# Picking one of eight experts on VectorE: predicated copies over four tiles in place of masked products and strided sums

## Chip, cores and metric

One Trainium2 chip, one core of it. The metric is the device time of one launch in microseconds, lower is better.

## What is computed

A small language-model tower on 8 sequences of 1024 tokens, width 64. The output is the residual stream after five stages:

```
h = tanh(concat(emb1[x // 128], emb2[x % 128]) @ W.T + b)
h = h + softmax(LN(h) LN(h)^T / 8) LN(h)
h = h + ffn8(LN(h))        # one of 8 experts, chosen by argmax
h = h + ssm(LN(h))         # silu, 5-tap convolution, recurrent scan, projection
h = h + moe64(LN(h))       # the two best of 64 experts
```

The change concerns the third line:

```
H = gelu(x @ W1 + b1)                      # 64 -> 256
probs = softmax(H @ Wg + bg); assign = argmax(probs)
for e in range(8):
    y = H @ Wd[e] + bd[e]                  # 256 -> 64
    out = out + where(assign == e, probs[:, e] * y, 0)
```

## The kernel before

Each sequence is a unit of work: T = 8 tiles of 128 tokens (tokens on the partitions, 64 values of `h` for each). All engines run their own instruction stream; semaphores order them. There are eight units with a front (embedding, attention, 8-expert layer) and, one unit behind, a back (state-space stage and router logits). Units 1 to 6 run in a loop of two (`looped`, with `DVE_MAIN` counted steps of VectorE for each turn). After unit 6, `route(0)` works out where the tokens of the first four sequences go; units 7 and 8 (the latter only a back) and `route(1)` follow, and then the 64-expert layer on TensorE with gathers by GpSimd.

The 8-expert layer computes all eight experts' outputs. For each tile, `expert_layer` on TensorE multiplies the hidden layer by `ffn_wd` (L766) into one PSUM bank `wide[t % 4]`, 512 columns that are 8 experts times 64. There are four such banks for eight tiles, so tile t from 4 on waits for the count `d_done` that VectorE raises when a bank is read. The first scores of the next unit's attention (`scores`, L710 and L712) use the same four banks and wait for the same count. `d_ready` tells VectorE that a tile's bank is full.

On VectorE, `expert_gate` makes `gate[:, 2]`, which is 1.0 at the first greatest logit and 0.0 elsewhere, `gate1[:, 3]`, which is one over the softmax sum (the chosen expert's probability), and `selp`, their product. `select` takes four tiles at a call. For a tile, `product` (L1072) multiplies the bank by `selp` into the SBUF buffer `dtmp`, and `total` (L1076) sums over the eight experts with a stride of 64 into `acc`. `add_experts` adds `acc` to `h` (L1089) and then the expert's bias from PSUM (L1091).

The order on VectorE in one unit is: back's layernorm and split, `context` (L1040 to L1043, the attention's result, first half), `top_two` in every other unit, `convolution`, `context` (second half), `scan`, layernorm and split for the 8-expert layer, `add_ssm` with the router's layernorm and split, `one_hot` for the next unit, `logits`, `expert_gate`, `select` of tiles 0 to 3, `first_rows` of the next unit (layernorm from L998, split, copies L1030 and L1032), `select` of tiles 4 to 7, `add_experts`.

The order on TensorE around it is: hidden layer, gate logits (L750) with tile 0's expert product and the back's router in between, the expert products of tiles 1 to 3, the next unit's `embedding` (L699), the expert products of tiles 4 to 7, the transpose of `selp` (L774) and the bias product (L779), the next unit's transposes (L678), which wait for `first_rows`, and then its attention. ScalarE copies transposes out of PSUM and takes the exponentials.

Helpers: `step` gives an instruction a count and makes the following one wait for it, `lagging` makes the following one wait for the one before this, and `alone` puts a semaphore increment of its own in front of an instruction, which takes over the wait.

Of the kernel before, what the change touches and what calls it, by code (L numbers as in the profile page):

```python
# [19 lines left out]
ALU = mybir.AluOpType  # L20
ACT = mybir.ActivationFunctionType
AX = mybir.AxisListType.X
F32 = mybir.dt.float32
# [3 lines left out]
U32 = mybir.dt.uint32  # L27

P = 128
D = 64  # L30
SEQS, SEQ = 8, 1024
T = SEQ // P
# [5 lines left out]
E8 = 8  # L38
# [20 lines left out]
def lm_tower(nc, a, out):  # L59
    ctx = ExitStack()  # L60
    with ctx:
        def sb(name, shape, dt=F32):
            return ctx.enter_context(nc.sbuf_tensor(name, shape, dt))

        def sem(name):
            return ctx.enter_context(nc.semaphore(name))
# [50 lines left out]
        xc, acc = (xca[:, k * T * D:(k + 1) * T * D].rearrange("p (t d) -> p t d", d=D) for k in range(2))  # L117
# [8 lines left out]
        gate = sb("gate", [P, 8, T, E8])  # L126
        gate1 = sb("gate1", [P, 4, T])
        selp = [sb(f"selp{s}", [P, T, E8]) for s in range(2)]
# [5 lines left out]
        gst = sb("gst", [P, 2, EX * (TH + 1) // 2])  # L134
        lg = [up[:, s, pad:pad + T * EX].rearrange("p (t e) -> p t e", e=EX) for s in range(2)]
        v8 = [sb(f"v8{s}", [P, T, 8]) for s in range(2)]
        i8 = [sb(f"i8{s}", [P, T, 8], U32) for s in range(2)]
        dtmp = [gst[:, s, 0:SEQ].rearrange("p (a e d) -> p a e d", a=2, d=D) for s in range(2)]

        used = [0]  # L140

# [49 lines left out]
              idx_all[:, :, :].rearrange("p a b -> p (a b)").bitcast(F32).rearrange("p (k t d) -> p k t d", k=TOP, d=D)]  # L191
        zeros = xn_all[:, TH:, :].rearrange("p t d -> p (t d)").bitcast(F32)

        wide = [ctx.enter_context(nc.psum_tensor(f"wide{i}", [P, 512], F32)) for i in range(4)]
        trp = [ctx.enter_context(nc.psum_tensor(f"trp{i}", [P, 512], F32)) for i in range(2)]
        outp = [ctx.enter_context(nc.psum_tensor(f"outp{i}", [P, 512], F32)) for i in range(2)]

# [26 lines left out]
        fd_ready, selp_ready, d_done = sem("fd_ready"), sem("selp_ready"), sem("d_done")  # L224
        conv_done, scan_done = sem("conv_done"), sem("scan_done")
        tok_mm, s_ready, pv_done = sem("tok_mm"), sem("s_ready"), sem("pv_done")
        h_ready, flog_ready, d_ready = sem("h_ready"), sem("flog_ready"), sem("d_ready")
# [24 lines left out]
        HALF = T // 2  # L252
# [33 lines left out]
        def parity(g):  # L286
            return g.n % 2
# [619 lines left out]
        def _(dve):  # L907
# [4 lines left out]
            def step(ins):  # L912
                at[0] += 1
                ins.then_inc(dve_step, 1)
                dve.wait_ge(dve_step, at[0] if base[0] is None else base[0] + at[0])

            def all_done():
                dve.wait_ge(dve_step, at[0] if base[0] is None else base[0] + at[0])

            def lagging(ins):  # L920

                at[0] += 1
                ins.then_inc(dve_step, 1)
                dve.wait_ge(dve_step, at[0] - 1 if base[0] is None else base[0] + (at[0] - 1))
# [6 lines left out]
            def looped(n, per, body):  # L931
                start = at[0]
                with dve.Fori(0, n) as it:
                    base[0] = it * per
                    body(it)
                    base[0] = None
                assert at[0] - start == per, at[0] - start
                at[0] = start + n * per
# [51 lines left out]
            def bc(ap, shape):  # L990
                return ap.to_broadcast(shape)

            SH = [P, T, D]
# [72 lines left out]
            def select(q, tiles):  # L1066

                s = parity(q)

                def product(t):  # L1070
                    dve.wait_ge(d_ready, q.count(T, t + 1))
                    return dve.tensor_tensor(dtmp[s][:, t % 2, :, :], wide[t % 4][:, :].rearrange("p (e d) -> p e d", d=D),  # L1072
                                             bc(selp[s][:, t, :].unsqueeze(2), [P, E8, D]), ALU.mult)

                def total(t):
                    return dve.tensor_reduce(acc[:, t, :], dtmp[s][:, t % 2, :, :].rearrange("p e d -> p d e"), AX, ALU.add)  # L1076

                for t in tiles[::2]:
                    lagging(product(t))
                    lagging(product(t + 1))  # L1080
                    dve.sem_inc(d_done, 1)  # L1081
                    lagging(total(t))
                    dve.sem_inc(d_done, 1)
                    lagging(total(t + 1))
                all_done()

            def add_experts(q):
                s = parity(q)
                step(dve.tensor_tensor(h[s][:, :, :], h[s][:, :, :], acc[:, :, :], ALU.add))  # L1089
                dve.wait_ge(bd_ready, q + 1)  # L1090
                step(dve.tensor_tensor(h[s][:, :, :], outp[s][:, :].rearrange("p (t d) -> p t d", d=D), h[s][:, :, :], ALU.add))  # L1091
# [63 lines left out]
            def unit(q, front=True, back=True, pre=True):  # L1155
# [23 lines left out]
                if front:  # L1179
                    expert_gate(q)  # L1180
                    select(q, range(4))
                if pre:
                    first_rows(q.after())
                if front:
                    select(q, range(4, T))
                    add_experts(q)
# [73 lines left out]

            looped(UNIT_LOOPS, DVE_MAIN, two_units)
            route(0)
# [26 lines left out]
            for g in range(SEQS):  # L1289
                half, t0 = g * T // TH, g * T % TH  # L1290
                tiles = slice(g * T, (g + 1) * T)
# [6 lines left out]

DVE_MAIN = 294


# [17 lines left out]
```

## Time and profile before

| | |
|---|---|
| median of 3 runs | 1117.63 us (1116.71 to 1118.64) |
| profiled execution | 1116.51 us, its span 1114.8 us |
| TensorE matmuls | 768.2 us busy, 69% |
| VectorE | 659.1 us busy, 59% |
| ScalarE | 313.3 us busy, 28% |
| GpSimd | 310.9 us busy, 28% |

A busy share says how much an engine does, not whether anything waits for it. Start times in the rows are microseconds from the start of the span.

### The profile page before, as it was taken

The page shows a single profiled execution, that of the slowest core. Times are in us where ns is not written, and L with a number is a line of the kernel's source. Part 1 is how long each engine was busy: PE and PEld are TensorE (multiplying, and loading weights), DVE is VectorE, ACT ScalarE, POOL GpSimd, SP SyncE. Part 2 cuts the span into 40 slices and gives each one's busy share as a digit, 9 for nine tenths or more (in the row PEclk, how much of TensorE's full clock was granted, in tenths as well). Part 3 has the DMA queues.
Part 4 walks back from the last instruction along what each step waited for, and adds up shares of the span by engine and source line. Part 5 has one row for each costly group of instructions (what it writes and reads, how often), then busy time and mean ns, then how long its engine had stood idle before and what let it go on. Part 6 is the DMA issues. An engine that isn't in the chain of part 4 may idle for free. (4 is left out here: it accounts for less than half of the span.)

```text
span 1114.8 us, 18007 instructions
## 1 busy us (share of the span) xinstructions
PE 768.2 (69%) x4499; PEld 553.6 (50%) x4502; DVE 659.1 (59%) x1766; ACT 313.3 (28%) x600; POOL 310.9 (28%) x290
## 2 busy tenths in 40 slices
PE   0638378889788897899854885336999899995000
PEld 0534266575565765647621662304777667774000
DVE  4265977988688878678797778576222212225111
ACT  0312143252443533426301541112232233221000
POOL 0054630000000000000000577304772077602775
PEclk9878687889879979698785887555555555555555
DMA  2945201000000000000100000101333133322111
GB/s 59 373 80 94 39 1 20 1 1 20 1 0 19 0 19 1 0 0 0 73 3 1 17 25 26 29 0 43 92 93 83 59 86 92 90 74 62 45 35 36
DMA packets 80755, 49.94 MB, mean 45 GB/s; under 512 B 54593, under 2 KB 73409, under 8 KB 79553
## 3 DMA queue, kind: packets, MB, share of 16 engines
q1 hardware_dynamic: 72512, 40.99, 14.0%
q0 software_dynamic: 8192, 8.40, 2.8%
q8 instruction: 17, 0.28, 0.1%
q14 instruction: 34, 0.27, 0.1%
HBM read 17.87 MB, written 23.10 MB: 37 GB/s over the span
## 5 line engine op out<-in xcount | busy, mean ns | idle before, releaser
L500 POOL DMA_INDIRECT xs_dram<-xn_all,x_rows x128 | 127.9, 999 | 568.3 <-DVEq L1237 529.9
L1283 DVE TENSOR_TENSOR ering<-outp,idx_all 128x64 f32<-128x64 f32 x256 | 57.5, 225 | 194.6 <-PE outp L899 182.7
L722 PEld LDWEIGHTS outp<-xn,ering 128*128 128x128 f32 x1024 | 140.3, 203 | 22.8 <-issue 4.1
L689 PE MATMUL wide<-ering,moe_w 128*128 128x128 f16 x768 | 129.0, 294 | 17.5 <-DVEq L1230 6.0
L722 PE MATMUL outp<-xn,ering 128*128 128x65 f32 x1024 | 135.0, 280 | 1.1 <-ACT ering L549 0.6
L899 PE MATMUL outp<-moe_w,ht 128*128 x512 | 124.9, 427 | 11.2 <-DVEq L1273 6.2
L640 ACT ACTIVATE ht<-wide,moe_b 128x128 f32<-128x128 f32 x256 | 73.6, 368 | 198.0 <-PE wide L689 195.5
L899 PEld LDWEIGHTS outp<-moe_w,ht 128*128 128x128 f32 x512 | 113.9, 328 | 21.5 <-issue 20.0
L766 PE MATMUL wide<-ffn_wd,ht 128*128 128x512 f32 x256 | 122.3, 629 | 0.5 <-DVEq L1081 0.5
L689 PEld LDWEIGHTS wide<-ering,moe_w 128*128 x768 | 85.1, 118 | 58.4 <-issue 47.1
L678 PE MATMUL trp<-ident,xs 128*128 128x128 f16 x384 | 38.3, 266 | 96.1 <-DVEq L1026 59.6
L536 ACT ACTIVATE xt<-trp 128x512 f16<-128x512 f16 (+1 forms) x56 | 34.2, 656 | 232.8 <-PE trp L678 232.8
L549 ACT ACTIVATE ering<-wide 128x512 f32<-128x512 f32 x128 | 74.9, 598 | 69.8 <-PE wide L712 69.8
L512 POOL DMA_INDIRECT idx_all<-ys_dram,y_rows x64 | 63.9, 998 | 71.6 <-DMA ys_dram<-ering 52.4
L678 PEld LDWEIGHTS trp<-ident,xs 128*128 128x128 f16 x384 | 31.2, 121 | 104.6 <-issue 104.5
L512 POOL DMA_INDIRECT xn_all<-ys_dram,y_rows x64 | 60.4, 944 | 63.3 <-DMA ys_dram<-ering 44.1
L766 PEld LDWEIGHTS wide<-ffn_wd,ht 128*128 128x128 f32 x256 | 49.2, 199 | 55.3 <-issue 54.4
L793 PE MATMUL outp<-ssm_w2bc,gst 128*128 128x64 f32 x128 | 40.8, 422 | 36.9 <-DVEq L1109 36.9
L1076 DVE TENSOR_REDUCE xca<-gst 128x64 f32<-128x512 f32 x64 | 62.6, 1020 | 0.0
L710 PE MATMUL wide<-hots,xt 128*128 128x512 f16 x128 | 55.2, 431 | 9.5 <-ACT hots L536 9.5
L712 PE MATMUL wide<-hots,xt 128*128 128x512 f16 x128 | 55.3, 432 | 0.0
L793 PEld LDWEIGHTS outp<-ssm_w2bc,gst 128*128 128x128 f32 x128 | 34.4, 328 | 38.8 <-DVEq L1109 38.8
(197 smaller groups left out, 1074.2 us busy)
## 6 DMA issues: line engine op xcount, KB each, us to landing
xs_dram<-xn_all SPq DMA_DIRECT2D x8, 1024.0 KB, 15.1
ys_dram<-ering SPq DMA_DIRECT2D x64, 128.0 KB
idx_all<-idx_dram SPq DMA_DIRECT2D x8, 512.0 KB, 5.4
h_all<-in_L_ffn_W SPq DMA_DIRECT2D x8, 512.0 KB, 7.3
idx_all<-in_L_ffn_b SPq DMA_DIRECT2D x1, 2048.0 KB, 6.8
xs_dram<-xn_all,x_rows POOLq DMA_INDIRECT x128, 2.1
out<-h_all SPq DMA_DIRECT2D x8, 256.0 KB, 2.6
ering<-xs_dram SPq DMA_TRANSPOSE x64
```

The source lines that it names most:

```text
L500: pool.indirect_dma_start(out=xs_dram[half][:, :], out_offset=bass.IndirectOffsetOnAxis(ap=x_rows[half][:, k, t:t + 1], axis=0), in_=xn_al ...
L512: pool.indirect_dma_start(out=yg[half][:, k, t, :], out_offset=None, in_=ys_dram[half][:, :], in_offset=bass.IndirectOffsetOnAxis(ap=y_row ...
L549: act.activation(ering[:, i % 4, :], wide[i % 4][:, :], ACT.Exp, scale=D ** -0.5).then_inc(exp_done, 1)
L640: last = act.activation(hbt[u][:, j * P:(j + 1) * P], wide[u][:, j * P:(j + 1) * P], ACT.Relu, bias=moe_b1[:, bass.ds(e, 1)])
L678: last = pe.transpose(trp[turn_bank(k)][:, :].bitcast(F16)[:, j * P:(j + 1) * P], rows_, ident16[:, :])
L689: last = pe.matmul(out_, moving if weights_move else w, w if weights_move else moving, start=(part == 0), stop=(part == PARTS - 1))
L722: last = pe.matmul(outp[s][:, n * W65:(n + 1) * W65], ering[:, i % 4, n * P:(n + 1) * P], xn[s][:, m, :], start=(m == 0 and n == 0), stop= ...
L766: last = pe.matmul(wide[t % 4][:, :], ht[:, parity(q), c, t * P:(t + 1) * P], ffn_wd[:, c, :, :].rearrange("p e d -> p (e d)"), start=(c = ...
L793: pe.matmul(outp[s][:, t * D:(t + 1) * D], gst[:, s, t * P:(t + 1) * P], ssm_w2bc[:, :], start=True, stop=False)
L899: last = pe.matmul(outp[o][:, j * D:(j + 1) * D], hbt[u][:, j * P:(j + 1) * P], moe_w2[:, bass.ds(e, 1), :].rearrange("p a n -> p (a n)"), ...
L1076: return dve.tensor_reduce(acc[:, t, :], dtmp[s][:, t % 2, :, :].rearrange("p e d -> p d e"), AX, ALU.add)
L1283: last = dve.tensor_tensor(yb[:, u, j, :], outp[o][:, j * D:(j + 1) * D], moe_b2[:, bass.ds(e, 1), :].rearrange("p a n -> p (a n)"), ALU.add)
```

## The change

`select` works on four tiles at once. The four banks become one PSUM tensor `wides` so that one instruction can read the same 64 columns of all four. A plain copy takes expert 0's result into `acc`; for each expert from 1 to 7 a predicated copy overwrites `acc` where the mask `gate[:, 2, :, e]` isn't zero, with the mask broadcast over the 64 values. The wait is for all four tiles, and `d_done` is raised by four at the end. Since the mask carries no probability, `add_experts` multiplies `acc` by `gate1[:, 3]` first. `selp` is still made, for the biases.

```diff
-        dtmp = [gst[:, s, 0:SEQ].rearrange("p (a e d) -> p a e d", a=2, d=D) for s in range(2)]
...
-        wide = [ctx.enter_context(nc.psum_tensor(f"wide{i}", [P, 512], F32)) for i in range(4)]
+        wides = ctx.enter_context(nc.psum_tensor("wide", [P, 4, 512], F32))
+        wide = [wides[:, i, :] for i in range(4)]
...
-                def product(t):
-                    dve.wait_ge(d_ready, q.count(T, t + 1))
-                    return dve.tensor_tensor(dtmp[s][:, t % 2, :, :], wide[t % 4][:, :].rearrange("p (e d) -> p e d", d=D),
-                                             bc(selp[s][:, t, :].unsqueeze(2), [P, E8, D]), ALU.mult)
-
-                def total(t):
-                    return dve.tensor_reduce(acc[:, t, :], dtmp[s][:, t % 2, :, :].rearrange("p e d -> p d e"), AX, ALU.add)
-
-                for t in tiles[::2]:
-                    lagging(product(t))
-                    lagging(product(t + 1))
-                    dve.sem_inc(d_done, 1)
-                    lagging(total(t))
-                    dve.sem_inc(d_done, 1)
-                    lagging(total(t + 1))
-                all_done()
+                t0 = tiles[0]
+                dve.wait_ge(d_ready, q.count(T, t0 + HALF))
+                mine = acc[:, t0:t0 + HALF, :]
+                step(dve.tensor_copy(mine, wides[:, :, 0:D]))
+                for e in range(1, E8):
+                    alone(dve)
+                    step(dve.copy_predicated(mine, bc(gate[:, 2, t0:t0 + HALF, e].bitcast(U32).unsqueeze(2), [P, HALF, D]),
+                                             wides[:, :, e * D:(e + 1) * D]))
+                dve.sem_inc(d_done, HALF)
 
             def add_experts(q):
                 s = parity(q)
+                step(dve.tensor_tensor(acc[:, :, :], acc[:, :, :], bc(gate1[:, 3, :].unsqueeze(2), SH), ALU.mult))
                 step(dve.tensor_tensor(h[s][:, :, :], h[s][:, :, :], acc[:, :, :], ALU.add))
...
-DVE_MAIN = 294
+DVE_MAIN = 296
```

## Rows read from the trace of the kernel before

**Rows 1.** The page: span, busy time by engine, VectorE's busy tenths in 40 slices

```profile
span 1114.8 us, 18007 instructions
...
PE 768.2 (69%) x4499; PEld 553.6 (50%) x4502; DVE 659.1 (59%) x1766; ACT 313.3 (28%) x600; POOL 310.9 (28%) x290
...
DVE  4265977988688878678797778576222212225111
```

**Rows 2.** Groups of VectorE by form: total busy us, mean ns of one | idle before

```profile
L1076 DVE TENSOR_REDUCE xca<-gst 128x64 f32<-128x512 f32 x64 | 62.6, 1020 | 0.0
...
L1072 DVE TENSOR_TENSOR gst<-wide,selp 128x512 f32<-128x512 f32 x64 | 41.3, 684 | 4.3 <-DVE selp L1063 1.5 <-DVE xs L1032 1.3 <-PE wide L766 1.0
```

**Rows 3.** VectorE's timeline, unit 3: start us, us, what [idle before it]

```profile
341.98 1.29 DVE L1072 TENSOR_TENSOR gst<-wide,selp 128x512 f32<-128x512 f32 x2 [0.23 <-DVE selp L1063]
...
348.47 0.69 DVE L998 TENSOR_REDUCE stat<-h 128x8 f32<-128x512 f32 x1 [0.23 <-DVE xca L1076]
...
356.26 1.29 DVE L1072 TENSOR_TENSOR gst<-wide,selp 128x512 f32<-128x512 f32 x2 [0.22 <-DVE xs L1032]
...
362.51 0.69 DVE L1089 TENSOR_TENSOR h<-h,xca 128x512 f32<-128x512 f32 x1
363.23 0.69 DVE L1091 TENSOR_TENSOR h<-outp,h 128x512 f32<-128x512 f32 x1
```

**Rows 4.** TensorE's timeline, unit 3

```profile
338.96 5.40 PE L766 MATMUL wide<-ffn_wd,ht 128*128 128x512 f32 x12
344.20 1.56 PE L699 MATMUL outp<-table_parts,hots 128*128 128x64 bf16 x48
345.60 7.11 PE L766 MATMUL wide<-ffn_wd,ht 128*128 128x512 f32 x16
...
355.37 1.05 PE L678 MATMUL trp<-ident,xs 128*128 128x128 f16 x16 [1.07 <-DVEq L1028]
...
359.20 0.60 PE L710 MATMUL wide<-hots,xt 128*128 128x512 f16 x1 [1.19 <-ACT hots L536]
```

**Rows 5.** VectorE's timeline during the attention of unit 4

```profile
373.05 0.42 DVE L1041 TENSOR_TENSOR xca<-outp,stat 128x256 f32<-128x256 f32 x1
373.62 0.42 DVE L1043 TENSOR_TENSOR h<-h,xca 128x256 f32<-128x256 f32 x1
...
384.64 0.18 DVE L1040 RECIPROCAL stat<-outp 128x4 f32<-128x4 f32 x1 [0.62 <-PE outp L722]
```

**Rows 6.** TensorE's timeline, unit 4

```profile
408.12 7.09 PE L766 MATMUL wide<-ffn_wd,ht 128*128 128x512 f32 x12
...
416.45 7.11 PE L766 MATMUL wide<-ffn_wd,ht 128*128 128x512 f32 x16
...
425.09 1.07 PE L678 MATMUL trp<-ident,xs 128*128 128x128 f16 x16
```

**Rows 7.** Timelines of TensorE and VectorE around units 0, 6 and 7

```profile
131.19 1.87 PE L678 MATMUL trp<-ident,xs 128*128 128x128 f16 x16 [15.63 <-DVEq L1028]
...
588.85 3.59 PE L845 MATMUL trp<-ht,ones 128*128 128x512 bf16 x4 [16.95 <-DVEq L1196]
...
667.18 12.26 PE L766 MATMUL wide<-ffn_wd,ht 128*128 128x512 f32 x28
...
682.74 0.69 DVE L1089 TENSOR_TENSOR h<-h,xca 128x512 f32<-128x512 f32 x1
```

**Rows 8.** Stretches of 2 us: busy time by engine, then granted clock, DMA share

```profile
386.00:388.00 2.00, 0.00 (x0) 0.00 (x0) 2.00 (x1) 0.00 (x0) 0.00 (x0) 1.00 0.00 0
388.00:390.00 2.00, 1.71 (x8) 1.72 (x9) 1.71 (x5) 0.00 (x0) 0.00 (x0) 0.51 0.00 0
...
410.00:412.00 2.00, 2.00 (x3) 0.67 (x2) 1.67 (x6) 0.00 (x0) 0.00 (x0) 0.52 0.00 0
```

## The prediction

> **What bounds the kernel now.** The page comes first. TensorE is busy for 69% of the span and VectorE for 59% [rows 1], and from the 29th of the 40 slices on (780 us) VectorE is at two tenths or less but for one slice [rows 1]. That last stretch is the routed expert layer. The edit doesn't touch it, so it should keep its length and only start earlier or later. I number the eight units of the first stretch 0 to 7.
>
> Next comes the grouped view of VectorE. The 64 strided sums take 1020 ns each and the 64 products 684 ns [rows 2]. Together that is 104 us, which looks like much to win. What it is worth depends on what waits for it, so I read the two timelines of unit 3, VectorE [rows 3] and TensorE [rows 4].
>
> The first select runs from 341.98 until the next unit's layernorm starts at 348.47. That layernorm and its split release the transposes at 355.37, and the first scores follow at 359.20. The second select (356.26 to 362.5) and the additions run beside the attention. After the scores start, VectorE waits for TensorE: at 384.64 it sat idle until the last weighted product (0.62 us) [rows 5]. From there the loop closes: scan, layernorm, hidden layer, gate, first select. So in units 1 to 5 the path holds the **first** select, not the second. TensorE overlaps its own work with it: tiles 1 to 3 end at 344.36, and tiles 4 to 7 start at 345.60, because banks come free one by one under the select [rows 3, 4].
>
> **The change: price of one select.** Before, it takes 6.5 us (341.98 to 348.47), or 6.25 from 356.26 to the addition at 362.51 [rows 3].
>
> Afterwards it is one copy and seven predicated copies of 128x256 from PSUM. No such copy is in the trace. The nearest row is the 128x256 multiply out of PSUM with a broadcast operand, 0.42 us [rows 5]. A floor is the bare time of the 512-column PSUM product halved (0.34); a ceiling is that product's whole time, as if each element cost two steps (0.68) [rows 2]. I take 0.42: two streams in, one out, the same shape. The floor would make a select 3.77 us, between A and E below; the ceiling is B.
>
> Each predicated copy also stands behind a separate semaphore increment that takes its wait. Rows for the gap: with such an increment between two instructions 0.15 us (373.47 to 373.62) [rows 5], without one 0.03 us (363.20 to 363.23) [rows 3]. I take 0.15. A select is then 0.42 + 7 x 0.57 = 4.41 us, about 1.8 less than before. The added multiplication of 128x512 costs 0.72, as the two additions' spacing shows [rows 3], and in units 0 to 5 lies beside attention.
>
> The Trainium skill speaks to this gap ("VectorE: DVE Perf Modes", section "The DRAIN you can't avoid"): a semaphore between two vector operations costs nothing extra. By that the spacing would be 0.45 and the select 3.57 us; the gap of 0.15 in the row speaks against it where the increment is an instruction of its own. I keep it as a rival.
>
> **What the change adds: waits.** Two waits get coarser. (1) The select waits for all four tiles, where it began with one. (2) All four banks are given back at its end, where they came back one by one; tiles 4 to 7, then the selection's transpose, the bias product, the next transposes and the first scores queue behind that on TensorE.
>
> *Units 1, 3, 5, on unit 3's clock.* Tile 3 is there at 344.36, so the select runs 344.40 to 348.81; the following layernorm starts at 348.81 + 0.23 (the idle time before it in its row) = 349.04 instead of 348.47 (+0.6). TensorE starts tile 4 at 348.81 + 0.12 = 348.93 (0.12 is my estimate of a semaphore's way, the gap of 0.15 less that of 0.03), not 345.60. From that start the sequence up to the next transposes takes 8.64 us where nothing else holds it (416.45 to 425.09 in unit 4 [rows 6]), so they start at 357.57 instead of 355.37, and scores at 357.57 + 3.83 = 361.40 [rows 4]. The banks say the same: the second select starts at 356.84 and ends at 361.25, plus 0.12. Scores move from 359.20 to 361.4: **+2.2 us each, 6.6 in all**.
>
> *Units 2, 4.* Tile 3 is late here: 408.12 + 7.09 = 415.21 [rows 6]. The select can't start before 415.25 and ends at 419.66. TensorE then starts tile 4 at 419.78 instead of 416.45, and had no idle time up to 425.09, so all of it passes on: **+3.35 us each, 6.7 in all**.
>
> *Unit 6* is followed by routing; TensorE stands for 16.95 us behind VectorE [rows 7]. VectorE's own time counts: a first select that ends 1.8 later, a second that is 1.8 shorter, 0.72 more multiplication and some gaps: **+0.9**.
>
> *Unit 7* runs both selects in a row, with the expert matmuls underneath: 28 instructions in 12.26 us from 667.18, the addition at 682.74 [rows 7]. Tile 3 is there after 12 of them, at 672.43; the first select ends at 676.84, tile 4 starts at 676.96, tile 7 is there 7.11 later at 684.07, the second select ends at 688.48, and with 0.15 + 0.72 + 0.03 the addition stands at 689.4: **+6.65**.
>
> *Unit 0* runs beside GpSimd's splitting of weights. There TensorE waited 15.63 us for VectorE at 131.19 [rows 7], so shorter selects do pay: two times 1.8 less, 0.72 more, about -2.9. Some of it should be lost to the same slow instructions: **-2**.
>
> Sum so far: 6.6 + 6.7 + 0.9 + 6.65 - 2 = +18.9 us.
>
> **The clock.** TensorE now has no gap inside the first select. It gets one in each unit: embedding's 48 matmuls take 1.56 us after tile 3 [rows 4], then some 3 us are idle until the banks come back. The rows show what an idle stretch does: at 386 to 388 TensorE had nothing, and in 388 to 390 it was granted 0.51, which is the level of 1.2 GHz in place of 2.4 [rows 8]. A short low stretch also fell on tiles 1 to 3 of unit 4 (0.52 at 410 to 412 [rows 8]) and made 12 matmuls take 7.09 us where unit 3 had 5.40 [rows 4, 6]: 1.7 us. I put one such price on four of the six places (units 1 to 5 and 7): +6.8. The Trainium skill ("TensorE: Matmul & The Clock Gate", section "HAM oscillation — how this bites in real kernels") says the same of gaps between bursts of matmuls: the next burst starts at the low rate. It speaks against this change; the rows above agree.
>
> Total: +25.7. The profiled execution took 1116.5 us (its span 1114.8 and 1.7 around it), so about 1142 to 1143. The median of the runs is 1.1 above that execution: 1117.6 + 25.7 = **1143**.
>
> **The rivals.**
> A. As above, chance 0.53. Own range: without the clock's price 1136, with it at all places and unit 0's gain gone 1149.
> B. A predicated copy takes two steps per element, 0.69 us. Select 0.42 + 7 x 0.84 = 6.3 us, as long as before. Scores then wait for the second select: unit 3's first ends at 350.70, its second at 365.02, scores +5.9; units 2 and 4 about +7.3; unit 6 +4.6; unit 7 +10.4; unit 0 +1. Sum 17.8 + 14.6 + 16 = 48, with the clock 55 to 57: 1174. For it: the strided sum costs more than its elements [rows 2]; against: the copy's innermost run is contiguous. Chance 0.15.
> C. The other side: VectorE's own load sets the unit's length. Place: the loop's return from scores to gate, where VectorE waits only 0.62 us at 384.64 [rows 5]. Then 16 x 1.8 less and 8 x 0.72 more come off: -23 us, 1094. It decides if the late tile 3 doesn't hold the select and the scores don't hold VectorE; the first would need tiles 1 to 3 over 2.4 us sooner. Against it: 344.36 and 415.21 are in the rows, and VectorE waits at 384.64, however little. Chance 0.10, of which 0.02 for a draw of the two effects.
> D. The low clock lasts through tiles 4 to 7 in every unit. They take 14.2 in place of 7.1 us, tile 7 holds the second select, the scores come another 6.3 us later in five units, 6 in unit 6, 7 in unit 7; less 6.8 already counted: +38 on top, 1181. For it: 0.51 after every idle stretch at 386 [rows 8]; against: in unit 4 the 16 matmuls after the low stretch took 7.11 us, the same per matmul as at full clock in unit 3 [rows 4, 6]. Chance 0.12.
> E. The semaphore increments are free. Select 3.57 us: units 1, 3, 5 +1.2, units 2, 4 +2.5, unit 6 -0.9, unit 7 +5, unit 0 -3.5. Sum +9.2, with the clock +16: 1134. The skill's section on DRAIN named above is its source. Chance 0.10.
>
> **The numbers.** Likeliest 1143. The range 1130 to 1174 takes in A, E and B, and leaves out C and D, 0.22, some of D's lighter forms inside. Faster or slower by over 0.2% (2.2 us) is about what these runs can tell from no change: faster 0.08, same 0.02, slower 0.90.
>
> **What would show it.** In the changed profile: predicated copies of 0.42 us at a spacing of 0.57 (B: 0.69; E: a spacing of 0.45); VectorE's busy time down by some 44 us (104 - 16 x 8 x 0.42 - 8 x 0.69) and its idle time up by more; an idle gap of 3 us before tile 4 with the releaser VectorE, and low clock behind some of these; tiles 4 to 7 no longer beside the first select; scores of unit 3 12.5 us after the first select ends, not 11. Units 1 to 5 should take some 2 to 5 us longer each, and the stretch from unit 7's gate to its addition 22 us, not 15. If the units are shorter while the gap is there, the path was VectorE's and my reading of the loop is wrong.

## The result

| | median | runs | ratio to before |
|---|---|---|---|
| before | 1118.14 us | 4 (1116.71 to 1119.46) | |
| changed | 1138.22 us | 4 (1136.43 to 1139.31) | 1.0178 [1.0158, 1.0199] |

The change makes the kernel 20.1 us slower; 1143 was forecast, with a range from 1130 to 1174. The span of the profiled executions grew by 22.6 us; all readings below are from these two executions.

### The profile page after: what moved, and what is told of

It reads as the page before. It is cut to its first block, busy times and chain, and to the rows that moved or that the text cites. A ratio compares the mean times of both kernels' runs of the same rounds, so it can differ in the third digit from the quotient of the medians.

```text
span 1137.4 us, 18033 instructions
## 1 busy us (share of the span) xinstructions
PE 776.7 (68%) x4499; PEld 556.6 (49%) x4502; DVE 622.2 (55%) x1774; ACT 312.5 (27%) x600; POOL 310.4 (27%) x290
## 4 chain that ended last, share of the span: by engine, by line
PE 56%; DVE 24%; issue 8%; POOL 5%; ACT 3%; SPq 2%; DMA 1%; DVEq 1%; POOLq 0%; ACTq 0%
PE wide L689 12%; PE outp L899 11%; PE wide L766 9%; PE outp L722 8%; POOL idx_all L512 5%; DVE xca L1076 4%; PE outp L793 3%; PE outp L750 3%; PE outp L795 2%; PE wide L710 2%; PE wide L712 2%; DVE gst L1102 2%; PE trp L678 1%; PE trp L689 1%; SPq L366 1%
## 5 line engine op out<-in xcount | busy, mean ns | idle before, releaser
L766 PE MATMUL wide<-ffn_wd,ht 128*128 128x512 f32 x256 | 134.8, 681 | 30.4 <-DVEq L1078 30.4
L766 PEld LDWEIGHTS wide<-ffn_wd,ht 128*128 128x128 f32 x256 | 53.8, 218 | 93.6 <-issue 61.5
L710 PE MATMUL wide<-hots,xt 128*128 128x512 f16 x128 | 53.9, 421 | 11.6 <-ACT hots L536 6.0
L1076 DVE COPY_PREDICATED xca<-gate,wide 128x256 f32<-128x256 uint32 x112 | 49.5, 442 | 16.3 <-DVE xca L1073 0.3
L712 PE MATMUL wide<-hots,xt 128*128 128x512 f16 x128 | 53.5, 418 | 0.0
```

The lines of the kernel that those rows point to most:

```text
L710: pe.matmul(wide[i % 4][:, :], xt[s][:, m * P:(m + 1) * P], xt_high[s][:, g * 512:(g + 1) * 512], start=True, stop=False)
L712: pe.matmul(wide[i % 4][:, :], xt[s][:, m * P:(m + 1) * P], xt_low[s][:, g * 512:(g + 1) * 512], start=False, stop=True).then_inc(s_ready, 1)
L766: last = pe.matmul(wide[t % 4][:, :], ht[:, parity(q), c, t * P:(t + 1) * P], ffn_wd[:, c, :, :].rearrange("p e d -> p (e d)"), start=(c = ...
L1076: step(dve.copy_predicated(mine, bc(gate[:, 2, t0:t0 + HALF, e].bitcast(U32).unsqueeze(2), [P, HALF, D]), wides[:, :, e * D:(e + 1) * D]))
```

## The profile after

The changed kernel's page and grouped view: the busy lines are to be held against [rows 1], and the last group stands where product and sum of [rows 2] stood.

```profile
span 1137.4 us, 18033 instructions
...
PE 776.7 (68%) x4499; PEld 556.6 (49%) x4502; DVE 622.2 (55%) x1774; ACT 312.5 (27%) x600; POOL 310.4 (27%) x290
...
L766 PE MATMUL wide<-ffn_wd,ht 128*128 128x512 f32 x256 | 134.8, 681 | 30.4 <-DVEq L1078 30.4
...
L1076 DVE COPY_PREDICATED xca<-gate,wide 128x256 f32<-128x256 uint32 x112 | 49.5, 442 | 16.3 <-DVE xca L1073 0.3 <-DVE xca L1076 0.2
```

VectorE is 37 us less busy (659.1 to 622.2) and the kernel is longer. The expert products of TensorE now have 30.4 us of idle time in front of them; it ends with L1078, the increment that gives four banks back. TensorE's matmul time rose by 8.5 us with the number of instructions unchanged.

Unit 3 on VectorE in the changed kernel, to be held against [rows 3]:

```profile
350.21 0.42 DVE L1073 COPY xca<-wide 128x256 f32<-128x256 f32 x1 [2.65 <-PE wide L766]
350.79 3.97 DVE L1076 COPY_PREDICATED xca<-gate,wide 128x256 f32<-128x256 uint32 x7
355.08 0.69 DVE L998 TENSOR_REDUCE stat<-h 128x8 f32<-128x512 f32 x1 [0.33 <-DVE xca L1076]
...
362.87 0.42 DVE L1073 COPY xca<-wide 128x256 f32<-128x256 f32 x1 [0.22 <-DVE xs L1032]
363.44 3.98 DVE L1076 COPY_PREDICATED xca<-gate,wide 128x256 f32<-128x256 uint32 x7
367.57 0.69 DVE L1082 TENSOR_TENSOR xca<-xca,gate 128x512 f32<-128x512 f32 x1
```

And on TensorE, against [rows 4]:

```profile
344.78 5.40 PE L766 MATMUL wide<-ffn_wd,ht 128*128 128x512 f32 x12
350.01 1.56 PE L699 MATMUL outp<-table_parts,hots 128*128 128x64 bf16 x48
354.86 7.13 PE L766 MATMUL wide<-ffn_wd,ht 128*128 128x512 f32 x16 [3.29 <-DVEq L1078]
...
363.52 1.07 PE L678 MATMUL trp<-ident,xs 128*128 128x128 f16 x16
...
367.54 0.39 PE L710 MATMUL wide<-hots,xt 128*128 128x512 f16 x1 [1.63 <-DVEq L1078]
```

The select is shorter, 4.55 us (350.21 to 354.76) where it was over 6. But VectorE waits 2.65 us for tile 3 in front of it, and TensorE then stands 3.29 us in front of tile 4. The first scores come 22.6 us after the gate (344.96), not 20.05.

Unit 4 is the one whose tile 3 was late already [rows 6]. TensorE, then VectorE:

```profile
414.09 7.09 PE L766 MATMUL wide<-ffn_wd,ht 128*128 128x512 f32 x12
...
425.87 9.90 PE L766 MATMUL wide<-ffn_wd,ht 128*128 128x512 f32 x16 [3.29 <-DVEq L1078]
```

```profile
421.23 0.42 DVE L1073 COPY xca<-wide 128x256 f32<-128x256 f32 x1 [4.34 <-PE wide L766]
...
435.81 0.42 DVE L1073 COPY xca<-wide 128x256 f32<-128x256 f32 x1 [2.15 <-PE wide L766]
```

Tiles 4 to 7 take 9.90 in place of 7.11 us behind the gap, and hold the second select as well (2.15 us idle). Their first 4 us show why, with the granted clock at 0.50 (first line below). The gap alone doesn't decide that: unit 3 has the same 3.29 us and its 16 matmuls took 7.13 us. The two lines below the first are the start of unit 4's attention (scores start at 367.54) in the changed kernel; the columns are as in [rows 8]:

```profile
426.00:430.00 4.00, 4.00 (x5) 1.72 (x6) 3.67 (x13) 0.00 (x0) 0.00 (x0) 0.50 0.01 2
...
367.54:371.54 4.00, 4.00 (x28) 2.92 (x28) 3.72 (x7) 2.17 (x4) 0.00 (x0) 1.00 0.00 0
371.54:375.54 4.00, 4.00 (x34) 3.57 (x33) 3.38 (x16) 1.85 (x4) 0.00 (x0) 1.00 0.01 2
```

In the kernel before, the same attention started at half clock, and did fewer matmuls in the same time (x14 against x28):

```profile
359.20:363.20 4.00, 4.00 (x14) 2.53 (x15) 3.97 (x6) 1.79 (x3) 0.00 (x0) 0.50 0.00 0
363.20:367.20 4.00, 4.00 (x29) 3.36 (x29) 3.71 (x10) 1.48 (x3) 0.00 (x0) 0.88 0.00 0
```

So the clock took in one place and gave in another. I cut every profile at two marks, the gate (L1052) and the first scores (L710), and sum over units. All starts come from the timelines:

| us | gate to next scores, units 1 to 5 | scores to gate, units 1 to 7 | unit 7, gate to the addition to h | median |
|---|---|---|---|---|
| before | 101.1 | 372.5 | 15.4 | 1117 to 1118 |
| changed | 122.4 | 361.4 | 24.6 | 1138.2 |
| masked, both waits | 133.8 | 359.8 | 26.5 | 1155.0 |
| masked, late start | 118.3 | 375.6 | 19.7 | 1144.5 |
| masked, late giving back | 118.9 | 364.5 | 21.8 | 1135.1 |
| predicated last four | 109.6 | 366.3 | 19.3 | 1121.8 |
| predicated first four | 120.2 | 363.3 | 22.7 | 1135.9 |
| two increments | 123.6 | 368.6 | 26.3 | 1150.2 |
| gap filled | 116.3 | 365.4 | 24.2 | 1132.4 |
| predicated in pairs | 109.3 | 389.7 | 17.9 | 1146.8 |
| contiguous sum | 97.0 | 364.4 | 14.2 | 1099.2 |
| filled before scores | 101.9 | 367.3 | 15.4 | 1109.7 |
| contiguous and filled | 97.0 | 360.6 | 14.2 | 1098.1 |

For the change: +21.3, -11.1 and +9.2. Unit 6 adds 3.2 (gate to next scores 58.2 to 61.4), unit 0 takes 0.8 off, and 0.8 lies elsewhere: together the 22.6 us of the span.

**Where the 11.1 us come from.** They are not all clock. By unit, scores to gate changed by -0.1, -0.5, -2.9, -2.4, -2.9, -2.4 and +0.1 us (units 1 to 7). These are the whole stretches of units 3 and 4, first before, then changed:

```profile
282.09:339.15 57.06, 46.34 (x295) 36.46 (x296) 40.10 (x124) 25.28 (x35) 0.00 (x0) 0.79 0.04 9
359.20:408.31 49.11, 43.70 (x295) 34.90 (x296) 40.02 (x124) 24.97 (x35) 0.00 (x0) 0.85 0.03 8
```

```profile
290.78:344.96 54.18, 46.55 (x295) 36.81 (x296) 36.99 (x119) 25.33 (x35) 0.00 (x0) 0.78 0.05 10
367.54:414.28 46.74, 41.33 (x295) 33.46 (x296) 37.44 (x120) 24.69 (x35) 0.00 (x0) 0.89 0.03 9
```

In unit 4 the same matmuls took 2.4 us less at a higher clock (0.85 to 0.89), which is the whole saving; unit 6 is alike. In unit 3 the matmul time and the clock hardly moved (46.34 to 46.55 us, 0.79 to 0.78), and yet it is 2.9 us shorter. There TensorE stands still until VectorE has finished the back's layernorm and split, before and after:

```profile
300.39 1.01 PE L678 MATMUL trp<-ident,xs 128*128 128x128 f16 x8 [5.43 <-DVEq L1026]
```

```profile
305.97 1.01 PE L678 MATMUL trp<-ident,xs 128*128 128x128 f16 x8 [2.35 <-DVEq L1026]
```

These transposes start 18.30 us after the scores before and 15.19 us after, since the scores start late and VectorE is that much further on. Unit 5 shows the same (18.09 and 15.00). So VectorE is the path from the gate of units 2 and 4 to these transposes, both selects included. That way got 3.1 us longer (38.73 to 41.83 us from unit 2's gate), because two waits of 4.3 and 2.1 us for the tiles cost more than the shorter selects saved. Of the 11.1 us, 5.8 in units 3 and 5 are thus a delay of the scores that VectorE's path didn't share, and some 5 in units 2, 4 and 6 are clock. From gate to gate, units 3 to 4 and 5 to 6 grew by only 0.2 and 0.1 us, the other stretches from unit 1's gate to unit 7's by 3.2 to 3.3 us each.

## The experiments

**1 to 3. The waits without the predicated copies.** Three kernels keep the masked products and strided sums of before.

```diff
# both waits                                          (late start: first line alone;
+                dve.wait_ge(d_ready, q.count(T, tiles[0] + HALF))    late giving back: the rest alone)
                 for t in tiles[::2]:
...
-                    dve.sem_inc(d_done, 1)
                     lagging(total(t))
-                    dve.sem_inc(d_done, 1)
                     lagging(total(t + 1))
                 all_done()
+                dve.sem_inc(d_done, HALF)
```

> The kernel before (masked products, strided sums) with the two coarser waits alone: the select waits for all four tiles, and the four banks are given back at its end. Theory (the waits and the length of the first select set the time): each select keeps its 6.25 us, so scores come 5.9 us later in units 1, 3, 5 and 7.3 in units 2 and 4; with units 6 and 7 some +45 over the kernel before: 1155 to 1172 us. Rival (what costs is the predicated copies themselves, reading four banks at once): within 3 us of the kernel before, 1115 to 1121.

Measured 1155.02 us, 1.0354 [1.0331, 1.0378]. Without one predicated copy the kernel is 38 us slower than before, and slower than the changed one. The gap in front of tile 4 is now 5.00 us, for the select is longer:

```profile
347.57 5.40 PE L766 MATMUL wide<-ffn_wd,ht 128*128 128x512 f32 x12
359.37 8.52 PE L766 MATMUL wide<-ffn_wd,ht 128*128 128x512 f32 x16 [5.00 <-DVEq L1085]
```

So the waits, with a select of the old length behind them, cost some 38 us. The predicated kernel, with the same waits, stands 17 us under this one by the medians and 20 by the ratios. The result stands at the lower end of what was expected; gate to scores is 6.5 to 6.7 us longer in units 1 to 5, and scores to gate is 12.7 us shorter in the table. No predicated copy can be the reason for that: VectorE is as busy in its selects as before.

> The kernel before with only the late start: the select waits for all four tiles, banks are still given back one by one. Theory: first select 2.4 us later in units 1, 3, 5 (344.4 instead of 342.0 in unit 3), 3.7 in units 2, 4 and 6, about 4 in unit 7: +22, 1136 to 1146 us, and no gap of TensorE ahead of tile 4 of more than 1 us. Rival (only the giving back matters, since VectorE has time to spare): 1116 to 1122.

Measured 1144.45 us, 1.0246 [1.0228, 1.0263]. Theory held: the later starts are 27 us in all, and TensorE has no gap of more than 0.84 us ahead of tile 4.

> The kernel before with only the late giving back of the four banks. Theory: tile 4 starts at the end of the first select, and the next scores wait for the end of the second: +3.4 us in units 1 to 5, +7 in unit 7, and the low clock behind the new gap: 1140 to 1152 us. Rival (the tiles 4 to 7 have slack beside the next layernorm): 1117 to 1124.

Measured 1135.12 us, 1.0155 [1.0131, 1.0179]: 18 us, below the range. Gate to scores grew by 3.3 to 4 us a unit as expected, but scores to gate shrank by 8.0 us, which I had not counted. The two waits alone add to 45.5 us, together they are 38. Why they don't add is not shown; the late start alone leaves no gap ahead of tile 4 that both could share.

**4, 5. One select at a time.** A masked select that leaves the probability to `add_experts`, beside the predicated one:

```diff
-                    select(q, range(4))
+                    select_masked(q, range(4))        # or the same for range(4, T)
```

> The changed kernel, but the first select (tiles 0 to 3) is the masked product and strided sum of before, tile by tile; only the second select is the predicated one with its two coarse waits. Theory (the path holds the first select; the second reaches it only through the banks that the next scores want): scores 1.6 to 2 us later in units 1 to 5, unit 7 about +2, no gap ahead of tile 4: 1121 to 1129 us. Rival (both selects weigh alike): half of the change's loss, and half of the saving in unit 7 too, 1128 us or more, with the gap's share gone.

Measured 1121.77 us, 1.0061 [1.0042, 1.0080]. Theory held for the total, for units 1 to 5 (scores 1.6 to 1.8 us later) and for the missing gap; unit 7 grew by 3.9 us, not 2. From unit 2's gate to the transposes of unit 3 it is 37.65 us, 1.1 less than before: there the shorter second select does pay.

> The changed kernel, but the second select (tiles 4 to 7) is masked and tile by tile; only the first is predicated with its two coarse waits. Theory: nearly the whole loss of the change, +15 to +22 over the kernel before: 1131 to 1140 us, gate to next scores 22 to 24 us in units 1, 3, 5 and 24 to 26 in units 2 and 4. Rival (both selects weigh alike): 1127 us.

Measured 1135.92 us, 1.0178 [1.0151, 1.0205]. The first select alone costs 18.8 us, the second alone 4.7; their sum is a little more than the change's 20.1. That speaks against "both weigh alike". Gate to scores is 22.2 us in units 1, 3 and 5 as expected, but 26.8 in units 2 and 4, over the 24 to 26 expected.

**6. The price of a separate increment.**

```diff
                 for e in range(1, E8):
                     alone(dve)
+                    alone(dve)
```

> The changed kernel with a second separate semaphore increment ahead of each predicated copy. It tells the price of such an increment. Theory (0.12 us each, since the spacing is 0.57 for a copy of 0.42): spacing 0.66 to 0.70, a select 0.6 to 0.8 us longer, about 4 to 9 us over the changed kernel: 1141 to 1147. Rival (the 0.15 is the wait alone, and an increment is free): spacing stays at 0.57 and the time within 2 us of 1138.

Measured 1150.23 us, 1.0306 [1.0280, 1.0332]. VectorE in unit 3:

```profile
350.26 0.45 DVE L1077 COPY_PREDICATED xca<-gate,wide 128x256 f32<-128x256 uint32 x1 [0.24 <-DVE xca L1073]
350.95 0.44 DVE L1077 COPY_PREDICATED xca<-gate,wide 128x256 f32<-128x256 uint32 x1 [0.24 <-DVE xca L1077]
351.62 0.44 DVE L1077 COPY_PREDICATED xca<-gate,wide 128x256 f32<-128x256 uint32 x1 [0.24 <-DVE xca L1077]
```

The spacing is 0.68, 0.09 more than the changed kernel's 0.59 ((3.97 - 0.44) / 6). A separate increment is not free. The Trainium skill ("VectorE: DVE Perf Modes", "The DRAIN you can't avoid") says a semaphore after an operation costs nothing extra; for an increment that is an instruction of its own this case shows 0.09 to 0.12 us, and the measurement decides. The total moved by 12 us by the medians (14 by the ratios), more than expected: seven increments are 0.7 us a select, and gate to scores grew by just 1.2 us over five units, but scores to gate grew by 7.3 us. The low clock fell elsewhere: in units 4 and 6 the clock from scores to gate is 0.83 here and 0.89 in the changed kernel, and they are 3 us longer each. No run has the same copy with its wait on itself and no increment.

**7. What the gap costs in clock.** Three matmuls into an idle bank, ahead of tile 4:

```diff
                 for t in tiles:
+                    if t == 4 and filled:           # filled=True in the signature
+                        for _ in range(3):
+                            pe.matmul(trp[0][:, :], ht[:, parity(q), 0, 0:P],
+                                      ffn_wd[:, 0, :, :].rearrange("p e d -> p (e d)"), start=True, stop=True)
                     if t >= 4:
```

> The changed kernel with three matmuls more (128x512 f32, into a bank that nothing reads then) ahead of tile 4 in each unit, so that TensorE has no long gap while it waits for the banks. They leave the output as it is. Theory that the gap costs clock: the 16 matmuls of tiles 4 to 7, now 8.7 to 9.9 us in units 1, 2, 4, 6 and 7, take 7.1 in all; 5 to 9 us less than the changed kernel: 1128 to 1134. Rival (the clock falls for other reasons, or what it costs here is given back in the attention behind it): within 3 us of the changed kernel, 1135 to 1141.

Measured 1132.37 us, 1.0142 [1.0125, 1.0159]: 5.9 us under the changed kernel by the medians and 4.0 by the ratios, whose intervals touch, for more work. Tile 4 waits as before for the banks, but tiles 4 to 7 now run at full rate in units 1 to 6; this is unit 3:

```profile
348.77 2.82 PE L765 MATMUL trp<-ffn_wd,ht 128*128 128x512 f32 x6
352.23 7.13 PE L770 MATMUL wide<-ffn_wd,ht 128*128 128x512 f32 x16 [0.64 <-DVEq L1082]
```

Gate to scores fell by 6.1 us against the changed kernel, unit 6 by 3.6 (61.4 to 57.7) and unit 7 by 0.4, where tiles 4 to 7 still took 8.83 us; scores to gate rose by 4.0. So the rival is right in part: some of it is given back in the attention.

**8. Can VectorE's time in the select be worth something?** The kernel before, with the experts' weights turned once in the setup, so that the sum reads without a stride (the product's broadcast of `selp` is turned with them; it takes 685 ns as before):

```diff
-        ffn_wd = sb("ffn_wd", [P, CH, E8, D])
+        ffn_wd = sb("ffn_wd", [P, CH, D, E8])
...
+                step(dve.tensor_copy(ffn_wd[:, c, :, :], ffn_wd_in[c].rearrange("p e d -> p d e")))
...
-                    return dve.tensor_reduce(acc[:, t, :], dtmp[s][:, t % 2, :, :].rearrange("p e d -> p d e"), AX, ALU.add)
+                    return dve.tensor_reduce(acc[:, t, :], dtmp[s][:, t % 2, :, :], AX, ALU.add)
```

> The kernel before, still masked and tile by tile, with the experts' weights turned once in the setup so that a bank holds the eight experts of one value side by side; the sum then reads without a stride. Theory: a sum takes 0.69 instead of 1.02 us, a select 1.3 us less, of which the first in units 1, 3, 5 and both in unit 7 count: -5 to -10 us with 1.5 us more setup: 1108 to 1114. Rival (VectorE's time in select is hidden everywhere): 1117 to 1120.

Measured 1099.20 us, 0.9839 [0.9815, 0.9864], better than both kernels and than expected. The sum's row, against [rows 2]:

```profile
L1079 DVE TENSOR_REDUCE xca<-gst 128x64 f32<-128x512 f32 x64 | 40.6, 675 | 0.0
```

1020 ns fell to 675. The Trainium skill ("SBUF — State Buffer", note on cachelines in "Door 1: The DMA port swizzle") says that reads which cross into a new 16-byte line each time pay; the row agrees with that for a stride of 64 floats, though no run tells this reason from another. Of the 18 us, gate to scores gives 4.1, scores to gate 8.1, units 0 and 6 with unit 7's tail most of the rest. The middle part is only partly select time: from unit 2's gate to the transposes of unit 3, where VectorE is the path, it is 2.2 us less (38.73 to 36.55), while units 2 and 6 are 2.1 and 2.5 us shorter from scores to gate at a higher clock (0.85 and 0.84 to 0.89).

**9. Is it the clock that scores to gate hides?** The kernel before, one matmul more between the transposes and the first scores:

```diff
                     transposes(q, 0)
+                    if back:
+                        extra(outp[parity(q)], q.before())
                     xt_there(q, 0)
...
+            def extra(bank, g):
+                pe.matmul(bank[:, :], ht[:, parity(g), 0, 0:P], extra_cols, start=True, stop=True)
```

> The kernel before with one matmul more (128x512 f32, into a bank that the attention then overwrites) between the transposes and the first scores of units 1 to 7, where TensorE stands 1.2 us. It leaves the output as it is. Theory (what the changed kernel gets back in the stretch from scores to gate is clock: its attention of unit 4 starts at full clock, that of before at half): scores to gate 2 to 3 us shorter in three to five units, 1104 to 1113 us. Rival (it comes from VectorE's freed time, not from the clock): 1115 to 1120.

Measured 1109.68 us, 0.9932 [0.9915, 0.9950]: 7 us faster with more work and nothing of VectorE's touched. The profiled execution is the slowest of the six (1113.09 us) and shows about half of that. The start of unit 6's attention, first this kernel, then the kernel before:

```profile
503.65:507.65 4.00, 4.00 (x27) 2.79 (x26) 3.93 (x6) 2.17 (x4) 0.00 (x0) 0.94 0.00 0
```

```profile
505.83:509.83 4.00, 4.00 (x14) 2.53 (x15) 3.97 (x6) 1.79 (x3) 0.00 (x0) 0.50 0.00 0
```

Theory held in the total. In the profiled execution, though, only unit 5 lost over 2 us from scores to gate (57.1 to 55.0); unit 6, shown here, lost 1.65, unit 4 0.8 and the others less; not three to five. That the clock can be worth 7 us doesn't show that all of the changed kernel's 11.1 us were clock; units 3 and 5 above say otherwise.

**10. Finer waits for the predicated copies.**

```diff
+                for t0 in tiles[::2]:
+                    dve.wait_ge(d_ready, q.count(T, t0 + 2))
...
+                    dve.sem_inc(d_done, 2)
```

> The changed kernel with its predicated copies over two tiles at a time: it waits for two tiles and gives back two banks. A copy of 128x128 should take 0.29 and stand 0.44 apart, so four tiles take 6.6 us, 2.2 more than in the changed kernel and a little more than the masked form. Theory (the loss is in the two coarse waits): no gap ahead of tile 4, gate to next scores 20 to 22 us, 1115 to 1126 us. Rival (what counts is VectorE's time in the select): slower than the changed kernel, 1145 us or more.

Measured 1146.80 us, 1.0261 [1.0234, 1.0289]. My number failed, and the rival's was right. TensorE in units 3 and 4:

```profile
353.76 7.33 PE L766 MATMUL wide<-ffn_wd,ht 128*128 128x512 f32 x16
364.52 1.40 PE L678 MATMUL trp<-ident,xs 128*128 128x128 f16 x16 [1.83 <-DVEq L1028]
...
369.08 0.61 PE L710 MATMUL wide<-hots,xt 128*128 128x512 f16 x1 [1.79 <-DVEq L1079]
...
372.71 0.61 PE L710 MATMUL wide<-hots,xt 128*128 128x512 f16 x1 [1.74 <-DVEq L1079]
```

The gap before tile 4 is gone, and gate to scores is 21.8 us as expected (26.7 in unit 4 of the changed kernel): that part of the theory held. But four tiles now take 7.05 us (350.23 to 357.28), not 6.6; so the first select ends later than before the change, and the second holds the banks through the first scores. TensorE stands three times (1.83, 1.79, 1.74), and the granted clock is 0.50 from 365.1 to 377.1 in three stretches of 4 us. Scores to gate grew by 17 us, with TensorE 22 us more busy at the same work (313.5 to 335.7 us) and a granted clock of 0.70 to 0.78 where it was 0.79 to 0.85. So the price of a select counts as well, at both ends; cutting the wait is no use if the copies get dearer for it.

**11. Both gains.** Experiment 8 with experiment 9's matmul.

> The contiguous sum of the earlier run with the same extra matmul ahead of the scores. Theory: the two gains add where both apply, 1088 to 1097 us. Rival (the contiguous sum already got its surplus from the clock, so nothing is left): 1097 to 1101.

Measured 1098.13 us, 0.9835 [0.9817, 0.9854], the same as experiment 8 within the intervals. The rival's number was right. Its reason, that the work had already moved to where the clock is high, fits units 2 and 6, which take 46.7 us from scores to gate in both kernels; beyond that it is not shown.

## Why the prediction was right

Direction, cost and the two waits came out; the total of +25.7 was 5.6 too high, inside its own range (1136 to 1149). That it came so near is partly luck: at the places it counted, the profiles show +33 (21.3 + 9.2 + 3.2 - 0.8) where it had 25.7, and 11.1 us that it had not foreseen come off elsewhere.

- **Price of a select.** Forecast 0.42 for a copy at a spacing of 0.57, 4.41 us. Measured 0.44, 0.59 and 4.55. Rival B's two steps per element are out, and so is E (0.45 spacing).
- **First select on the path.** Right as far as the next scores: +2.5 us in units 3 and 5 (2.2 forecast), but +3.7 in unit 1, where tiles 4 to 7 took 8.83 us at low clock. Experiments 2, 4 and 5 show it.
- **VectorE after the scores.** Wrong for half of the units. "After the scores start, VectorE waits for TensorE" was read in unit 4 and taken for units 1 to 5. In units 1, 3 and 5 of the kernel before, TensorE waits 6.6, 5.4 and 5.2 us for VectorE, so the place that rival C named is real, and both selects lie on that way. Rival C's time is refuted all the same, with 37 us less busy and 20 us slower: what the selects save is more than used up by waiting for tiles 3 and 7. On VectorE's way to these transposes lie, in units 3 and 5, also 3.2 us in which it stood for no reason that the profile shows (idle "issue" ahead of L998), before and after.
- **VectorE's busy time.** Down by 37 us, not 44: the copies took 56 us in place of 54 and the added multiplications 7.0 in place of 5.5; the rest was not traced.
- **Late banks.** Right: the gap is 3.29 us (some 3 forecast), with the releaser that was named. Experiments 1 to 3 show that waits, not copies, cost.
- **Units 2 and 4.** Forecast 3.35 each plus 1.7 for the clock, measured 6.2. The clock's price was too small there: 16 matmuls took 9.90 us, 2.8 more, and held the second select, which was rival D's mechanism in a mild form. In units 3 and 5 the same gap cost no clock at all (7.13 us). Four of the six places, as forecast, paid: 1.7, 2.8, 2.8 and 2.2 us in units 1, 2, 4 and 7.
- **Unit 6.** Forecast +0.9, measured +3.2, by the same cause (9.91 us for tiles 4 to 7).
- **Unit 7.** Forecast 6.65 and 1.7 of clock, measured 9.2.
- **Unit 0.** Forecast -2, measured -0.7 (36.8 against 37.6 from gate to scores, 0.1 later at the gate).
- **The term that was missing.** Scores to gate is 11.1 us shorter. Some 5 us of it are clock: I let the clock only take, and it also gave, as the low stretch that fell on the start of the attention in units 4 and 6 is not there after the change. The other 5.8 us, in units 3 and 5, are VectorE's path, as above. Experiments 1 and 3 bear that out without one predicated copy: there too the scores wait for the second select, and the transposes of units 3 and 5 come 14.7 to 14.9 us after them in place of 18.1 to 18.3. Why the low clock falls on one unit and not on another with the same gap stays open.

## What to carry to other kernels

Before batching tiles into one instruction, look at what the tile-by-tile form overlaps. Here 1.8 us of VectorE per call bought a wait for the last tile and a late return of all banks, and the four-way batch stood on the one stretch where both engines had worked together. To speed up such a step, make its instructions cheaper and leave its waits alone: an unstrided sum gave 18 us, of which clock is a part. And read more than one unit of a loop before saying which engine it waits for: here, in the first half of the attention, TensorE waited for VectorE in units 1, 3 and 5 and not in units 2, 4 and 6.

## What the runs showed of the hardware

- A copy with a predicate from PSUM, 128x256 with a broadcast mask, takes 0.44 us, 128x128 0.30 us (experiment 10). So 128 columns more cost 0.14 us; the products with a broadcast operand, 0.42 us for 256 columns and 0.68 for 512, give about the same per column.
- A matmul whose result nobody reads can pay for itself where it stands in an idle stretch of TensorE: 4 to 6 us in experiment 7, 7 in experiment 9, nothing that the intervals show in experiment 11.
- Shifting work by some 2 us moves the half-clock stretches (1.2 GHz) onto other work. From scores to gate, the same 295 matmuls of unit 4 took 41.3 us of TensorE at a clock of 0.89 in the changed kernel, 43.7 at 0.85 before and 45.9 at 0.78 in experiment 10. The cut at gate and scores shows swings from -12.7 to +17 us that no edit named, part clock and part VectorE's place beside the scores. An effect of less than some 10 us in such a kernel needs that cut, with clock and waits beside it, before it is put down to the edit.
